# Cross-attention scores with zero-padded queries over all 128 partitions, products for the maxima in pairs, and the first maxima moved into the stage before

## The chip, the cores and the metric

The kernel runs on one core of a Trainium2 chip. The metric is the device time of one execution in microseconds (us). Engines in the text: PE is TensorE (matrix products), DVE is VectorE, ACT is ScalarE, POOL is GpSimd, and SP is the engine that issues most DMAs. Engines run their own instruction streams in order and meet through semaphores.

## The reference

Eight batches (B = 8) of 256 tokens (S) of width 128 (D) attend to 1601 context vectors (K), twice, with a small layer after each attention. Cut to what matters:

```python
# layer 0: one head of width 128, all 1601 keys, no mask
x = x + tanh(g_xattn[0]) * softmax((layernorm(x) @ W + b) @ ctx.T) @ ctx
x = x + tanh(g_ffn[0]) * ternary_linear(round_to_8_bits(layernorm(x)))
# layer 1: 16 heads of width 8, masked keys
q = layernorm(x) @ w_q + b_q ; k = ctx @ w_k + b_k ; v = ctx @ w_v + b_v
s = q_h @ k_h.T / sqrt(8)            # per head; masked keys get a large negative number
x = x + tanh(g_xattn[1]) * (softmax(s) @ v_h) @ w_o
x = x + tanh(g_ffn[1]) * mixture_of_8_experts(layernorm(x))   # top 2 of 8, hidden 688
```

In the second attention the kernel computes only the last 400 keys (TAIL) if the mask allows it: a flag, made from the mask, chooses between a slow general branch (never taken with these inputs) and the fast branch.

## The kernel before, in words

The work runs in four stages: the first attention with its 8-bit layer (about 0 to 235 us of the span), the second attention (about 235 to 525 us), the output projection and the router (to about 575 us), and the experts with the way back (to the end).

**First attention.** A loop over rounds, one per batch; `round_(b)` on PE (L1530) and on DVE (L1079) handles the scores of batch b, the products of batch b-1 and the 8-bit layer and the queries of batch b-2 and b-3, interleaved in an order written out by hand. After the loop come `round_(B - 1)` to `round_(B + 2)`, which drain the pipeline: less and less work, in a chain that passes from DVE to POOL (a power for the inverse root, L556 and L562) to DVE to PE and back. Between the loop and `round_(B - 1)` PE multiplies `bad` by ones (L1583), DVE makes `flag` of it (`set_flag`, L1074), and PE waits for the flag (L1584).

Queries and keys are split by POOL into three bf16 parts each (`split`, L564) and saved to DRAM (`save_queries`, `save_keys` on SP). There they lie as 6 products of parts per component, so a bf16 product over 48 rows (6 x 8) gives a head's scores nearly exactly.

**Second attention.** `load_aug` (L429, SP) brings one half (4 of 8 pairs of heads) of the queries and keys of a batch into `qaug` and `kaug`: even heads in partitions 0 to 47, odd heads in 64 to 111, one more row with the mask (48 and 112), and three rows (49 to 51 and 113 to 115) with the parts of the negated maximum, which `load_max` (L442) fills by six DMAs per batch. Each half takes six DMAs.

Two products are made of them:
- `scores2` (L1649): 128 queries against 400 keys over 49 partitions, for the row maxima alone. A batch has 32 such units (2 query tiles x 16 heads). DVE reduces each to one maximum per query (`maximum2`, L1196). The banks of PSUM for it are a ring of three.
- `scoresT` (L1663): the transposed scores, keys on the output partitions. One step h makes four matmuls of 52 partitions x 256 queries: two key tiles for each head of a pair, the even head from partitions 0 to 51, the odd head from 64 to 115. ACT exponentiates the 1024 columns (L810), and PE multiplies them with the values (`weigh`, L1678: per step 4 products of 256 columns, 32 output partitions each, in fp32, which the trace shows as 8 matmuls).

A batch is `body(b)` (L1709): 16 steps; a step is `scores2`, `scoresT`, `scores2`, then `weigh` of five steps before. The `scores2` of a step are for the next batch (and from step 11 on for the one after it, its first 10 units: `EARLY`). In steps 6 and 7 `back` (L1694) transposes the previous batch's result; after step 11 `maxT` (L1657) transposes the 32 maxima, `split_max` (L1202, DVE, four operations) makes three bf16 parts of them, and `load_max` writes these into `qaug`.

Batch 0 has no batch before it, so a ramp (L1727 to L1732 on PE, L1235 to L1240 on DVE) makes its 32 maxima, `maxT`, `split_max` and the first 10 maxima of batch 1 before `body(0)`. SP issues the first `load_aug` after it has waited until all queries and keys are saved (L425 to L427) and for the flag.

Of the kernel before, what the change touches and what calls it, by code (L numbers as in the profile page):

```python
# [42 lines left out]
def build(nc, x, ctx_tiles, ctx_cols, mask, mask_head, mask_tail, w_first, w_rest, packed, we, out):  # L43
# [11 lines left out]
    H = 16  # L55
# [17 lines left out]
    RA = RM + 3  # L73
# [14 lines left out]
    with stack:  # L88
# [53 lines left out]
        low, high = sb("low", [128, 14400]), sb("high", [128, 29000])  # L142
# [24 lines left out]
        probs8 = two.take([128, 8, 4 * S])  # L167
        two.at = max(two.at, at_mask + (NT * (T0 - 1) + 3) // 4 + (NT * (TAIL + 1) + 3) // 4 + NT * TAIL // 2 + 8)
# [5 lines left out]
        qaug_words = [q.rearrange("p h s -> p (h s)").bitcast(fp32) for q in qaug]  # L174
        vaug = [two.take([TP, 4, H, 32]) for p in range(2)]
# [163 lines left out]
        class Ring:  # L339


            def __init__(self, b, off=0):
                self.off, self.k = off, 0
                if isinstance(b, int):
                    self.base = (0 if b < 0 else RAMP if b == 0 else RAMP + (QT * H + 3) * b - 2 if b < B - 1 else
                                 RAMP + (QT * H + 3) * (B - 1) - 2 - EARLY)
                else:
                    self.base = b * (QT * H + 3) + (RAMP - 2)
# [6 lines left out]
            def bank(self, k):  # L355
                return RING[(k + self.off) % 3]

# [11 lines left out]
        def _(sp):  # L369
# [26 lines left out]
            def round_(b, p, cur, prev, prev2, tiles, cols):  # L396
# [3 lines left out]
                if prev2:  # L400
                    save_queries(b - 2, p)
# [3 lines left out]
                if cur:  # L405
                    save_keys(b, p)

# [9 lines left out]
            with sp.Fori(1, B // 2 - 1) as i:  # L417
# [6 lines left out]
            sp.wait_ge(maskrow_saved, 16)  # L424
# [3 lines left out]

            def load_aug(m, p, c):  # L429

                pairs, loaded = slice(4 * c, 4 * c + 4), aug_loaded[c][p]
                row = maskrow_dram[m:m + 1, :] if isinstance(m, int) else maskrow_dram[ds(m, 1), :]
                for r in range(2):
                    lo = 64 * r
                    sp.dma_start(qaug[p][lo:lo + RS, pairs, :],
                                 of_parts(q_dram, m).rearrange("(h r d) g q -> r (d g) h q", d=DH, r=2)[r, :, pairs, :]).then_inc(loaded, 16)
                    sp.dma_start(kaug[p][lo:lo + RS, pairs, :],
                                 of_parts(k_dram, m).rearrange("(h r d) g q -> r (d g) h q", d=DH, r=2)[r, :, pairs, :]).then_inc(loaded, 16)
                    sp.dma_start(kaug[p][lo + RS:lo + RM, pairs, :],
                                 row.unsqueeze(1).to_broadcast([1, HP // 2, TAIL])).then_inc(loaded, 16)  # L440

            def load_max(n, p):  # L442
                sp.wait_ge(nm_ready, n + 1)
# [51 lines left out]
            with sp.Else():  # L495
                for m in range(2):
                    load_aug(m, m, 0)
                    load_aug(m, m, 1)
                load_max(0, 0)
# [25 lines left out]
        def _(pool):  # L525
# [21 lines left out]
            for p in range(2):  # L547
                nc.gpsimd.memset(qaug_words[p], ONES).then_inc(consts2_ready, 1)
# [48 lines left out]
            for b in range(1, 5):  # L597
                round_(b, b % 2)
            for i in order.loop(2, B // 2 - 1, 16):
# [300 lines left out]
        def _(dve):  # L900
# [178 lines left out]
            def round_(b, p):  # L1079
# [23 lines left out]
                if nxt:  # L1103
                    drain_xnT(b + 1)
                if prev2:
# [37 lines left out]
            set_flag()  # L1143
            for b in range(B - 1, B + 2):
                round_(b, b % 2)
# [47 lines left out]
            with dve.Else():  # L1193
                fast = Tally(dve, dve_fast)

                def maximum2(ring, p, u):  # L1196
                    n, k = ring.take()
                    dve.wait_ge(ring_filled, n + 1)
                    at = H * (u // 2 % QT) + HP * (u % 2) + u // 4
                    nc.vector.tensor_reduce(nm[p][:, at:at + 1], ring.bank(k)[:, 0:TAIL], AX.X, ALU.max, negate=True).then_inc(ring_drained, 1)  # L1200

                def split_max(ring, p):  # L1202

                    n, k = ring.take()
                    dve.wait_ge(ring_filled, n + 1)
                    src = ring.bank(k)[0:H, 0:S]
                    fast.link(nc.vector.tensor_copy(nmpart[p][:, 0, :], src))
                    nc.vector.tensor_tensor(nmres, src, nmpart[p][:, 0, :], ALU.subtract).then_inc(ring_drained, 1)
                    dve.wait_ge(ring_drained, n + 1)
# [791 lines left out]
```

## Time and profile before

| what | value |
|---|---|
| time, median of 3 runs (lowest to highest) | 760.06 us (757.04 to 760.48) |
| time of the profiled execution / its span | 760.97 us / 759.2 us |
| mean granted TensorE clock, share of full | 0.734 |
| busy in the span: PE / DVE / ACT / POOL | 640.0 / 400.4 / 264.0 / 116.8 us |
| DMA moved | 45.05 MB, mean 59 GB/s |

The span runs from the first to the last instruction; 1.8 us of the time lie outside of it. A matmul's end is modelled and matmuls overlap, so PE's busy time says where PE works, not how fast; the starts of successive matmuls say that. The granted clock has two levels here, 1.0 (2.4 GHz) and 0.50 (1.2 GHz); a number between them is a stretch with some of both.

### The profile page before, as it was taken

To read this page: it belongs to the slowest core of one execution; us is meant where nothing else is said; L and a number is where in the kernel's file an instruction comes from. 1 tells how busy PE (TensorE), PEld (TensorE's weight loads), DVE (VectorE), ACT (ScalarE), POOL (GpSimd) and SP (SyncE) were. 2 spreads that over 40 slices of the span, in tenths; PEclk is the share of its full clock that TensorE was granted. 3 is DMA by queue.
4 is the path that set the end of the run, shared out by engine and by line. 5 is a ranking of instruction groups with operands and counts; after the bars stand their busy time and mean duration, and the time that the engine had idled before them with its cause. 6 is when DMAs were issued, how large, how long until landed. Compare 5 with 4: busy or idle time off the path is not lost.

```text
span 759.2 us, 9999 instructions
## 1 busy us (share of the span) xinstructions
PE 640.0 (84%) x3206; PEld 306.3 (40%) x3206; DVE 400.4 (53%) x949; ACT 264.0 (35%) x389; POOL 116.8 (15%) x174
## 2 busy tenths in 40 slices
PE   3779888986742899999999999997634799999988
PEld 1455655664430133333333333224522444444446
DVE  1677876664751966656565665201668922222223
ACT  1331443332300055554555545553201432222211
POOL 1631433123422000000000000001320200000021
PEclk9889999998965555555555555555556999999999
DMA  7252324440113211111111111210000002211101
GB/s 260 82 213 80 117 87 121 141 141 22 49 58 85 47 28 29 28 29 43 42 29 27 28 28 29 78 42 0 1 0 0 0 1 71 105 58 58 58 1 56
DMA packets 31013, 45.05 MB, mean 59 GB/s; under 512 B 3064, under 2 KB 27264, under 8 KB 29824
## 3 DMA queue, kind: packets, MB, share of 16 engines
q1 hardware_dynamic: 30256, 40.76, 17.1%
q10 hardware_dynamic: 720, 3.83, 1.4%
q8 instruction: 20, 0.33, 0.2%
q14 instruction: 17, 0.14, 0.1%
HBM read 35.26 MB, written 9.12 MB: 58 GB/s over the span
## 4 chain that ended last, share of the span: by engine, by line
PE 53%; issue 22%; DVE 15%; DMA 3%; ACT 2%; POOL 2%; SPq 1%; DVEq 0%; POOLq 0%; ACTq 0%
PE PS L1689 17%; PE PS L1654 8%; PE PS L1474 6%; PE PS L1674 6%; PE PS L1439 4%; PE PS L1699 2%; DVE low L1200 2%; PE PS L1901 2%; DMA high<-in_mask_head_dram 2%; DVE high L975 2%; ACT low L708 1%; PE PS L1459 1%; PE PS L1816 1%; PE PS L1519 1%; SPq L447 1%
## 5 line engine op out<-in xcount | busy, mean ns | idle before, releaser
L1200 DVE TENSOR_REDUCE low<-PS 128x1 f32<-128x400 f32 x256 | 132.2, 566 | 77.4 <-PE PS L1654 77.3
L810 ACT ACTIVATE high<-PS 100x1024 f32<-100x1024 f32 x128 | 127.2, 1023 | 82.2 <-PE PS L1674 82.1
L1689 PE MATMUL PS<-high 100*32 100x256 f32 x1024 | 137.3, 633 | 0.9 <-ACT low L800 0.6
L1654 PE MATMUL PS<-high 49*128 49x400 bf16 x256 | 119.9, 522 | 14.7 <-DMA high<-mask_rows 12.6
L1674 PE MATMUL PS<-high 52*128 52x256 bf16 x512 | 111.3, 410 | 1.0 <-DMA high<-low 1.0
L1654 PEld LDWEIGHTS PS<-high 49*128 49x128 bf16 x256 | 29.9, 118 | 112.6 <-DVE low L1200 76.0
L1383 DVE TENSOR_TENSOR high<-PS,high 128x512 f32<-128x512 f32 x40 | 27.7, 692 | 77.2 <-PE PS L1860 77.2
L1439 PE MATMUL PS<-low 128*128 128x512 f32 (+1 forms) x128 | 55.2, 579 | 7.2 <-DVE flag L1077 5.8
L1474 PE MATMUL PS<-low 128*128 128x256 f32 (+1 forms) x208 | 55.5, 427 | 0.9 <-issue 0.9
L1689 PEld LDWEIGHTS PS<-high 100*32 100x32 f32 x1024 | 26.7, 140 | 54.6 <-issue 47.5
L873 ACT ACTIVATE high<-PS 128x512 f32<-128x512 f32 x40 | 23.9, 597 | 69.3 <-PE PS L1856 69.2
L1474 PEld LDWEIGHTS PS<-low 128*128 128x128 f32 (+1 forms) x208 | 43.4, 215 | 7.8 <-issue 1.0
L623 POOL TENSOR_TENSOR high<-high,zero 100x512 f32<-100x512 f32 x8 | 8.3, 1040 | 225.3 <-PE PS L1689 225.2
L1856 PE MATMUL PS<-high,low 128*128 (+1 forms) x80 | 41.7, 602 | 1.1 <-ACT high L864 1.1
L939 DVE TENSOR_REDUCE nmax<-PS 128x1 f32<-128x1601 f32 (+1 forms) x16 | 29.1, 1820 | 24.0 <-PE PS L1439 24.0
L1439 PEld LDWEIGHTS PS<-low 128*128 128x128 f32 x128 | 26.4, 217 | 36.4 <-issue 28.0
L1842 PE MATMUL PS<-high,low 128*128 128x512 f32 x80 | 40.9, 592 | 0.0
L1860 PE MATMUL PS<-high,low 128*128 (+1 forms) x80 | 40.9, 592 | 0.0
L1674 PEld LDWEIGHTS PS<-high 52*128 52x128 bf16 x512 | 32.1, 116 | 18.9 <-issue 8.6
L800 ACT ACTIVATE low<-PS 128x256 f32<-128x256 f32 x32 | 12.3, 385 | 72.1 <-PE PS L1689 72.1
L1459 PE MATMUL PS<-ident,low 128*128 128x128 f32 (+1 forms) x208 | 31.0, 282 | 4.5 <-ACT low L708 3.1
L716 ACT ACTIVATE low<-PS,nmax 128x1601 f32<-128x1601 f32 x16 | 25.5, 1593 | 26.3 <-DVE nmax L939 26.3
(209 smaller groups left out, 752.8 us busy)
## 6 DMA issues: line engine op xcount, KB each, us to landing
low<-in_experts_dram SPq DMA_DIRECT2D x8, 1080.0 KB, 5.0
low<-in_ctx_tiles_dram SPq DMA_DIRECT2D x8, 832.0 KB, 5.7
low<-in_ctx_cols_dram SPq DMA_DIRECT2D x8, 800.5 KB, 5.6
high<-k_parts SPq DMA_DIRECT2D x32, 150.0 KB
high<-q_parts SPq DMA_DIRECT2D x32, 96.0 KB
high<-in_mask_head_dram ACTq DMA_DIRECT2D x1, 2400.0 KB, 12.9
k_parts<-high SPq DMA_DIRECT2D x8, 300.0 KB, 5.5
k_parts<-high SPq DMA_DIRECT2D x8, 200.0 KB, 5.3
```

The lines of the kernel that those rows point to most:

```text
L810: nc.scalar.activation(probs8[0:TP, h % 8, :], ST[h % 2][0:TP, :], ACT.Exp).then_inc(P_ready, 1)
L939: nc.vector.tensor_reduce(nmax[:, ds(u, 1)], S_ps, AX.X, ALU.max, negate=True).then_inc(max_done, 1)
L1200: nc.vector.tensor_reduce(nm[p][:, at:at + 1], ring.bank(k)[:, 0:TAIL], AX.X, ALU.max, negate=True).then_inc(ring_drained, 1)
L1439: last = nc.tensor.matmul(S_ps[:, lo:hi], projT[p][:, 128 * q:128 * q + 128], ctxT[p][:, lo:hi], start=True, stop=True)
L1459: last = nc.tensor.transpose(bank_[0:rows, 128 * n:128 * n + 128], prob[q][:, 128 * t:128 * t + rows], ident[:, :])
L1474: last = nc.tensor.matmul(O_ps[:, 0:S], ctxN[p][0:rows, t, :], probT[0:rows, t, :], start=t == 0, stop=t == KT - 1)
L1654: nc.tensor.matmul(claim(ring)[:, 0:TAIL], qaug[p][64 * r:64 * r + RM, pair, 128 * q:128 * q + 128], kaug[p][64 * r:64 * r + RM, pair, :], ...
L1674: last = nc.tensor.matmul(ST[h % 2][:, 512 * r + S * n:512 * r + S * n + S], kflat[p][rows, key:key + LW], qaug[p][rows, pair, :], start=T ...
L1689: last = nc.tensor.matmul(PV[32 * j:32 * j + 32, :], vaug[p][:, t, h, :], probs8[0:TP, slot, at:at + S], start=t == 0, stop=t == 3)
L1842: nc.tensor.matmul(bank[4 + p], wexp[p][:, at:at + 128], hid[k], start=c == 0, stop=False).then_inc(hid_used, 1)
L1856: nc.tensor.matmul(bank[k], wexp[p][:, 128 * c:128 * c + 128], rhs, start=True, stop=True).then_inc(a_filled, 1)
L1860: nc.tensor.matmul(bank[2 + k], wexp[p][:, at:at + 128], rhs, start=True, stop=True).then_inc(b_filled, 1)
```

## The change

The diff does four things.
- The queries in `qaug` get an own block of 256 columns for each head of a pair: `[128, 8, 2, 256]` instead of `[128, 8, 256]`. The even head's block is zero in the partitions of the odd head and the other way round; POOL writes ones and then blanks the other side with three `affine_select` per buffer (`blank_queries`), after rounds 1 and 2. The three parts of the maximum move to partitions 125 to 127, for both heads. `scoresT` is now two matmuls per step, each over all 128 partitions and 512 columns (both heads at once), instead of four of 52 partitions and 256 columns. `load_max` is three DMAs instead of six.
- In `body` the two `scores2` of a step stand side by side before `scoresT` (an even and an odd head: partitions 0 to 48 and 64 to 112), where `scoresT` stood between them.
- The first batch's 32 maxima, `maxT`, `split_max` and the 10 early ones stand before the flag's branch. 17 units on PE (15 on DVE) are spread between the steps of the first attention's last rounds, which are written out in one list; the others follow it. SP issues `load_aug` for batches 0 and 1 after its loop, before `round_(B - 2)`, and saves queries one round later (`b - 3`).
- The product for the flag and `set_flag` move into `round_(B - 1)`; PE waits for the flag only before the branch.

```diff
-    RA = RM + 3
+    RN = 125
-        qaug = [two.take([128, HP, S], bf16) for p in range(2)]
+        qaug = [two.take([128, HP, 2, S], bf16) for p in range(2)]
...
             def load_max(n, p):
                 sp.wait_ge(nm_ready, n + 1)
-                for r in range(2):
-                    for c in range(3):
-                        row = 64 * r + RM + c
-                        sp.dma_start(qaug[p][row:row + 1, :, :], nmpart[p][HP * r:HP * r + HP, c, :]).then_inc(nm_loaded[p], 16)
+                for c in range(3):
+                    row = RN + c
+                    sp.dma_start(qaug[p][row:row + 1, :, :, :].rearrange("p h r s -> p (h r) s"),
+                                 nmpart[p][:, c, :]).then_inc(nm_loaded[p], 16)
...
+            sp.wait_ge(maskrow_saved, 16)
+            sp.wait_ge(consts2_ready, 6)
+            for p in range(2):
+                sp.wait_ge(k_saved[p], 48)
+                sp.wait_ge(q_saved[p], 48)
+                load_aug(p, p, 0)
+                load_aug(p, p, 1)
             round_(B - 2, 0, True, True, True, True, False)
             round_(B - 1, 1, True, True, True, False, False)
-            save_queries(B - 2, 0)
-            save_queries(B - 1, 1)
+            for b in range(B - 3, B):
+                save_queries(b, b % 2)
+            load_max(0, 0)
...
+            def blank_queries(p):
+                order.link(nc.gpsimd.memset(qaug_words[p], ONES))
+                nc.gpsimd.affine_select(out=qaug_sides[p][:, :, 0, :], in_=qaug_sides[p][:, :, 0, :], compare_op=ALU.is_ge, fill=0.0,
+                                        base=RM - 1, pattern=[[0, HP], [0, S // 2]], channel_multiplier=-1)
...
-            pe.wait_ge(bad_ready, 1)
-            pe.wait_ge(projT_ready, B)
-            nc.tensor.matmul(M_ps[0:1, 0:3], ones_col[:, :], bad[:, :], start=True, stop=True).then_inc(bad_filled, 1)
+            round_(B - 1, 1)
...
+            queries(B - 3)
+            pe.wait_ge(consts2_ready, 6)
+            transposes(B - 1, 1, B, 0)
+            units(2)
+            quantised_T(B - 2)
+            product(B - 1, 1, 0, KT // 2)
+            units(1)
+            linear(B - 2)
+            product(B - 1, 1, KT // 2, KT)
+            units(2)
+            back_O(B - 1)
...
+            queries(B - 1)
+            units(QT * H - 17)
+            maxT(ramp, 0)
+            for u in range(EARLY):
+                scores2(ramp, 1, 1, u)
+            pe.wait_ge(x1_ready, B)
+            pe.wait_ge(y_read, B)
             pe.wait_ge(flag_ready, 1)
-            for b in range(B - 1, B + 3):
-                round_(b, b % 2)
...
                     for n in range(2):
                         key = pair * TAIL + TP * (2 * (h % 2) + n)
-                        for r in range(2):
-                            rows = slice(64 * r, 64 * r + RA)
-                            last = nc.tensor.matmul(ST[h % 2][:, 512 * r + S * n:512 * r + S * n + S], kflat[p][rows, key:key + LW],
-                                                    qaug[p][rows, pair, :], start=True, stop=True)
+                        last = nc.tensor.matmul(ST[h % 2][:, 2 * S * n:2 * S * n + 2 * S], kflat[p][:, key:key + LW],
+                                                qaug[p][:, pair, :, :].rearrange("p r s -> p (r s)"), start=True, stop=True)
...
-                        if units:
-                            scores2(ring, *units[0])
+                        for unit in units:
+                            scores2(ring, *unit)
                         scoresT(b, p, h)
-                        if units:
-                            scores2(ring, *units[1])
                         weigh_step(b, p, h, prev)
```

## Rows read from the trace of the kernel before

**Rows 1.** Page, 40 slices of the span: granted clock, tenths of full speed.
```profile
PEclk9889999998965555555555555555556999999999
```
**Rows 2.** Busy time per stretch: length, PE, PEld, DVE, ACT, POOL (instructions), clock, DMA share, GB/s.
```profile
94.60:118.00 23.40, 20.42 (x93) 14.26 (x93) 16.25 (x41) 8.47 (x15) 7.89 (x12) 0.93 0.39 117
243.90:267.50 23.60, 20.24 (x45) 4.16 (x45) 22.11 (x47) 0.00 (x0) 0.00 (x0) 0.50 0.25 55
270.50:482.20 211.70, 211.70 (x1514) 70.43 (x1510) 123.56 (x258) 112.10 (x131) 6.24 (x6) 0.50 0.12 30
526.00:530.00 4.00, 3.91 (x16) 3.24 (x16) 1.42 (x6) 1.85 (x6) 0.83 (x4) 0.50 0.00 0
530.10:533.40 3.30, 1.22 (x10) 1.02 (x9) 2.05 (x11) 0.76 (x3) 0.90 (x2) 0.99 0.00 0
```
**Rows 3.** Timeline, one step: start, length, engine, line, shapes, count, idle before.
```profile
289.75 0.51 PE L1654 MATMUL PS<-high 49*128 49x400 bf16 x1
289.76 0.72 PE L1674 MATMUL PS<-high 52*128 52x256 bf16 x3
...
290.62 1.08 PE L1689 MATMUL PS<-high 100*32 100x256 f32 x8
...
291.64 0.51 PE L1654 MATMUL PS<-high 49*128 49x400 bf16 x1
```
**Rows 4.** Timeline, steps of the last batch, without units.
```profile
499.08 0.61 PE L1674 MATMUL PS<-high 52*128 52x256 bf16 x4
...
500.63 1.12 PE L1699 MATMUL PS<-ident,low 128*128 128x128 f32 x4
...
501.68 0.61 PE L1674 MATMUL PS<-high 52*128 52x256 bf16 x4
```
**Rows 5.** Groups of instructions, 270 to 482: count, busy us, mean ns, idle before.
```profile
L1200 DVE TENSOR_REDUCE low<-PS 128x1 f32<-128x400 f32 x211 | 110.3, 567 | 62.1 <-PE PS L1654 62.1
L810 ACT ACTIVATE high<-PS 100x1024 f32<-100x1024 f32 x107 | 106.5, 1023 | 42.2 <-PE PS L1674 42.2
```
**Rows 6.** Timeline, end of the first attention and the ramp.
```profile
228.23 0.60 DVE L1019 TENSOR_SCALAR high<-x_sb,mvC,rstdC 128x128 f32<-128x128 f32 x2 [1.17 <-POOL rstdC L562]
...
230.10 1.22 PE L1510 MATMUL PS<-high,rest_sb 128*128 128x256 f32 x2 [0.52 <-DVE high L1025]
...
240.86 0.62 SPq L439 DMA_DIRECT2D high<-mask_rows  x1
...
243.92 0.84 PE L1654 MATMUL PS<-high 49*128 49x400 bf16 x3 [12.60 <-DMA high<-mask_rows]
...
244.47 15.49 DVE L1200 TENSOR_REDUCE low<-PS 128x1 f32<-128x400 f32 x32 [14.42 <-PE PS L1654]
...
260.01 0.60 PE L1660 MATMUL PS<-ident,low 128*16 128x128 f32 x2 [0.93 <-DVE low L1200]
...
262.30 4.04 SPq L447 DMA_DIRECT2D high<-low  x6
...
267.55 0.61 PE L1674 MATMUL PS<-high 52*128 52x256 bf16 x4 [0.37 <-DMA high<-low]
```
**Rows 7.** Busy time per stretch, PE alone: the round with the flag.
```profile
164.90:192.30 27.40, 20.31 (x94) 0.88 0.21 70
```
**Rows 8.** Groups of POOL's instructions: count, busy us, mean ns, idle before.
```profile
L548 POOL MEMSET high<- 128x1024 f32 x2 | 1.9, 962 | 0.0
L528 POOL TENSOR_SCALAR_AFFINE_SELECT ident<-ident 128x128 f32<-128x128 f32 x1 | 0.3, 294 | 0.2 <-POOL ident L527 0.2
```
**Rows 9.** Timeline of SP's queue, one half of `load_aug`: first and last issue.
```profile
292.61 0.32 SPq L435 DMA_DIRECT2D high<-q_parts  x1
...
295.32 0.64 SPq L439 DMA_DIRECT2D high<-mask_rows  x1
```
**Rows 10.** Timeline, start of the last batch and end of the second attention.
```profile
489.52 0.61 PE L1674 MATMUL PS<-high 52*128 52x256 bf16 x4 [0.63 <-DMA high<-low]
...
525.39 0.06 DVE L1251 MEMSET dve_slot<- 128x1 f32 x1
```

More of the change, by code:

```diff
@@ L140, in take @@
                 return v
[L142 removed]
+        low, high = sb("low", [128, 14400]), sb("high", [128, 29200])
         one = Carver(low)
@@ L167, in build @@
         probs8 = two.take([128, 8, 4 * S])
+        vaug = [two.take([TP, 4, H, 32]) for p in range(2)]
         two.at = max(two.at, at_mask + (NT * (T0 - 1) + 3) // 4 + (NT * (TAIL + 1) + 3) // 4 + NT * TAIL // 2 + 8)
@@ L1233, in body @@
                     return ring
-                ramp = Ring(-1, 1)
-                for u in range(QT * H):
-                    maximum2(ramp, 0, u)
-                split_max(ramp, 0)
-                for u in range(EARLY):
-                    maximum2(ramp, 1, u)
                 body(0, 0, False, True, True)
@@ L1580, in _, with claim @@
                 round_(2 * i + 2, 0)
-            pe.wait_ge(bad_ready, 1)
-            pe.wait_ge(projT_ready, B)
-            nc.tensor.matmul(M_ps[0:1, 0:3], ones_col[:, :], bad[:, :], start=True, stop=True).then_inc(bad_filled, 1)
+            round_(B - 1, 1)
+            def claim(ring, ahead=True):
+                n, k = ring.take()
+                behind = ring.behind(k) if ahead else 0
+                if not (isinstance(n, int) and n <= behind):
+                    pe.wait_ge(ring_drained, n - behind)
+                return ring.bank(k)
@@ new lines, in scores2, with maxT @@
+            def scores2(ring, n, p, u):
+                if u % H == 0:
+                    pe.wait_ge(aug_loaded[u // H][p], half(n, p, 96, 96))
+                pair, q, r = u // 4, u // 2 % QT, u % 2
+                nc.tensor.matmul(claim(ring)[:, 0:TAIL], qaug[p][64 * r:64 * r + RM, pair, r, 128 * q:128 * q + 128],
+                                 kaug[p][64 * r:64 * r + RM, pair, :], start=True, stop=True).then_inc(ring_filled, 1)
+            def maxT(ring, p):
+                at = claim(ring, False)
+                for q in range(QT):
+                    last = nc.tensor.transpose(at[0:H, 128 * q:128 * q + 128], nm[p][:, H * q:H * q + H], ident[:, :])
+                last.then_inc(ring_filled, 1)
@@ new lines, in _, with units @@
+            ramp = Ramp()
+            def units(n):
+                for _ in range(n):
+                    scores2(ramp, 0, 0, ramp.k)
+            queries(B - 3)
+            pe.wait_ge(consts2_ready, 6)
+            transposes(B - 1, 1, B, 0)
+            units(2)
+            quantised_T(B - 2)
+            product(B - 1, 1, 0, KT // 2)
+            units(1)
+            linear(B - 2)
+            product(B - 1, 1, KT // 2, KT)
+            units(2)
+            back_O(B - 1)
+            units(2)
@@ L1584, in _ @@
+            tokens_c(B - 2)
+            units(2)
+            queries(B - 2)
+            units(2)
+            quantised_T(B - 1)
+            units(1)
+            linear(B - 1)
+            units(3)
+            tokens_c(B - 1)
+            units(2)
+            queries(B - 1)
+            units(QT * H - 17)
+            maxT(ramp, 0)
+            for u in range(EARLY):
+                scores2(ramp, 1, 1, u)
+            pe.wait_ge(x1_ready, B)
+            pe.wait_ge(y_read, B)
             pe.wait_ge(flag_ready, 1)
-            for b in range(B - 1, B + 3):
-                round_(b, b % 2)
@@ L1640, in _ @@
             with pe.Else():
[L1641 to L1661 removed]
                 def scoresT(b, p, h):
                     if h == 0:
[L1666 removed]
+                        pe.wait_ge(nm_loaded[p], half(b, p, 48, 48))
                     if not (isinstance(b, int) and b == 0 and h < 2):
@@ L1725, in body @@
                     return ring
-                ramp = Ring(-1, 1)
-                for u in range(QT * H):
-                    scores2(ramp, 0, 0, u)
-                maxT(ramp, 0)
-                for u in range(EARLY):
-                    scores2(ramp, 1, 1, u)
                 body(0, 0, False, True, True)
```

159 lines of the change are left out of this document (95 added, 64 removed).

## The prediction

> **What bounds the kernel now.** First the slices of the page: PE's clock stands at or near full speed in the first attention and in the experts, and at half for the whole second attention, slices 13 to 30 [rows 1]. Then busy time by stretch: from 270.5 to 482.2 us PE is busy in every one of 211.7 us, DVE in 58%, ACT in 53%, and the granted clock is 0.50 without a break, 1.2 GHz [rows 2]. So PE alone sets the time there, at the lower of its two levels. Then the timeline of one step: it starts at 289.75, its `weigh` at 290.62, the next step at 291.64, 1.89 us in all [rows 3]. Sixteen of them, two `back` of 1.05 [rows 4] and one `maxT` (0.52 by the same reckoning: 2 x 0.21 of stream and a switch) make a batch of 32.8 us.
>
> The step comes apart like this. A first `scores2` and the `scoresT` start within 10 ns of each other [rows 3], as they use different halves of the array; each half streams 400 + 2 x 256 = 912 columns, 0.76 us at 1.2 GHz. `weigh` streams 8 x 256 columns of fp32, four products side by side, 0.85 us (like the 4 transposes of `back`, which take 1.05 with a switch). That leaves 0.11 us where PE goes from half-array to quarter-array products (0.87 - 0.76) and 0.16 where it goes back (1.02 - 0.85); from a full-array product to a half-array one it is 0.20 [rows 4]. I call these switches.
>
> Two stretches before it are bound otherwise. The ramp: PE waits 12.6 us for `load_aug`, then DVE reduces 32 units in 15.49 us, 0.48 each, and 5.25 us pass from the issue of the maxima's DMAs to `body(0)` at 267.55 [rows 6]. And the flag's round lasts 27.4 us, an earlier round 23.4 [rows 2, 7].
>
> **The change, part by part.**
>
> *The flag.* PE no longer stands still between the loop and the last round: -4.0 us, the difference of the two [rows 2, 7]. Cover: the round trip to DVE now lies beside the last round's products. If it isn't covered there, 0.
>
> *The ramp.* The units need `load_aug` of batch 0, which SP now issues right after its loop, ahead of the last two rounds of 23 us each, so the 12.6 us wait goes. Of the chain of the last rounds, the queries of batch 7 start at 230.10 [rows 6]; 4.0 earlier by the flag, that is 226.1. Fifteen maxima of 0.48 are inserted in DVE's list before that point, 7.2 us. DVE has waits there like the 1.17 us for POOL's power [rows 6], four of that size or larger and some of 0.5 to 0.8 us for PE, so most are covered; between 0 and 7.2 us I take 2: about 228. What is left is 17 units, 8.2 us, to 236.5; from the last maximum to the maxima's DMAs 2.35 us (244.47 + 15.49 to 262.30), to 238.9; three issues instead of six at 0.67 each, 2.0, and 1.2 to land, to 242.1. The ten early maxima take 4.8 us from 238.9 and hold PE to 243.7; then PE reads the flag and enters the branch, which had been hidden in the 12.6 us: 0 to 3 us, I take 1.3. `body(0)` at 245, against 267.55: -22.5 together, so -18.5 for the ramp. SP's other work, saving batch 7's queries, stands ahead of `load_max` and is done near 237. If no maximum hid, -13; if all did, -21.
>
> *POOL.* The blanking is a memset of 2048 words (twice the 0.96 us) and three `affine_select` of 1024, by the 0.29 us for 128 and the slope of the memsets 1 to 2.4 us each [rows 8]: 5 to 9 us per buffer, in rounds 1 and 2, where POOL is busy for a third of a round (7.89 of 23.4 us [rows 2]). The second can delay `rstd_c` behind it by up to 3 us. The two memsets of `qaug` at the start go. 0, bounds -1 and +3.
>
> *The steps.* Pairs now stream 400 columns at once (0.33 us at 1.2 GHz), `scoresT` streams 2 x 512 columns through the full array (0.85), `weigh` is unchanged (0.85), and there are three switches instead of two. At 1.2 GHz that is 2.04 + 0.42 = 2.46 us, slower than 1.89. At 2.4 GHz the streams are 1.02.
>
> So the clock decides. What the trace shows of it: PE at 0.50 although busy without a gap, for 211.7 us in which the products are 49*128, 52*128 and 100*32, parts of the array side by side, with a `back` of full shape twice a batch; also in the ramp, with 49*128 alone [rows 2, 3]. And 128*128 products that had kept PE busy for 3.91 of 4.00 us from 526.0 were followed by 3.3 us at 0.99, so 2.4 GHz, from 530.1 on [rows 2]. In the first attention, all full shapes, PE is busy only 87% of the time and mostly at full clock, 0.93 [rows 2]. So idle time is not what keeps the second attention slow; the shape of the products is what differs. The change turns `scoresT`, 0.85 of about 2.46 us, into the full shape; `weigh` and the pairs stay as they are, and the first five steps of `body(0)` have no `weigh`, so well over half of their stream is full-shape. No row shows a mix like this at either level. I take it that the clock rises.
>
> At 2.4 GHz a step is 1.02 us of stream and three switches, which cost 0.21 if they scale with the clock and 0.46 if they don't; I take 0.32, so 1.34. A batch: 16 x 1.34 = 21.4, two `back` 1.1, `maxT` 0.3. Now SP's queue comes close: six issues of a half take 3.35 us [rows 9], landing took 2.4 more (241.48 to 243.92 [rows 6]), 5.8 in all, and from the `scoresT` that frees a half to the first unit that needs it there are three to four steps, 5 us: a stall of 0.8, twice a batch. Sum 24.4 us. DVE needs 19.1 (58% of 32.8), ACT 17.4, so neither binds [rows 2, 5].
>
> Seven batches of 24.4 make 170.8; less 3.8 for five steps that lack `weigh` (batch 0, 0.5 each) and five that lack units (batch 6, 0.26 each): 167. Before, they took 222.0, from 267.55 to 489.52 [rows 6, 10]. The last batch took 35.9 [rows 10], 26.9 for 16 steps of 1.55 and two `back` [rows 4], 9.0 for the tail (five `weigh`, two `back` and their drains, of which some 6 are stream). It has no units, so ACT binds it at 17.4; the tail loses half of its stream, 6.0 is left: 23.4. Change: -55 - 12.5 = -67.5.
>
> **Sum** against the profiled execution's own 760.97 us (0.1% above the median of the runs): -4.0 - 18.5 - 67.5 = -90.0, so 671 us. Of the steps' term the lower bound is DVE's 19.1 a batch (-102), the upper is unscaled switches and 2.5 us of stalls, 27.6 a batch (-42). With the ramp's bounds: 634 to 701.
>
> The Trainium skill, TensorEngine Tiling (Array Packing), Key Properties, says that changing the tiling mode drains TensorE, which speaks against this change: it adds a mode to each step. The trace agrees, with 0.11 to 0.20 us a switch; the sum has them.
>
> **The rivals.**
>
> *The clock stays at 1.2 GHz: slower.* The padding then only doubles PE's stream for `scoresT`. A batch is 16 x 2.46 + 2.1 + 0.52 = 42.0 us, +9.2, seven times +64; the last batch's step goes from 1.55 to 1.99, +7. With -22.5 from the start: 809 us (790 to 825). It decides from a step of about 2.06 us on, where the losses of the batches eat the 22.5. For it: PE was already always busy, and more than half of a step's stream keeps its split shapes. Against: the only full-shape stretches that are this dense got the clock.
> The Trainium skill, TensorE: Matmul & The Clock Gate, Part 1, has the clock follow how busy PE has been. By that rule padding changes nothing, since PE was busy throughout, and the time would be this rival's; but by it the clock should have been high before, and the trace shows 0.50 at 100% busy, so it doesn't hold for these shapes.
>
> *The clock comes and goes.* If the mix suffices in some stretches only, half of the steps at either level give (671 + 809) / 2 = 740 (701 to 785).
>
> *The ramp doesn't get shorter,* since the maxima only move from one DVE list to another and the chain of the last rounds takes all 15: +5.5 on the forecast, 677. This is inside the forecast's range.
>
> *SP becomes the bound:* landings of 5 us instead of 2.4 would stall each half by 3.4 instead of 0.8, 5.2 a batch, 36 us: 707. For it: the DMAs' windows shrink by a quarter. Against: DMA engines are 12% busy [rows 2]. I count it in the case of 740.
>
> **How the numbers follow.** The clock rises and stays: 0.66, at 671, own range 640 to 701. It comes and goes, or SP binds: 0.13, around 740. It stays low: 0.21, at 809. Runs of this kernel tell 0.5%, about 4 us, from no change. Faster: the first case and nearly all of the second, 0.78; slower: the third, less a little in which the switches cost less than thought, 0.20; the same 0.02. The range takes in the first two cases and the lower edge of the third: 640 to 795.
>
> **What would show it.** In the profile after: the granted clock near 1.0 from the first steps of `body(0)` to its end (if 0.50, the rival); 256 `scoresT` matmuls of 128*128 with 512 columns; a pair of units that start within some 10 ns; a step of 1.3 to 1.4 us; the first `scoresT` near 245 us; no idle PE before the last round of the first attention. A batch far above 24.4 us at full clock would show a wait that I sized too small: on a half of `load_aug`, on `load_max`, or on DVE behind `split_max`.

## The result, and the profile after

The changed kernel takes 698.53 us (median of 4 runs, 694.95 to 701.09) against 758.55 us of the kernel before: a ratio of 0.922, 95% interval 0.914 to 0.929. Timed again (run e5 below) it is 0.919 (0.913 to 0.925). The forecast was 671 us: the direction and the main mechanism came true, but 60 of the 90 us came. The profiled execution after took 700.91 us, its span is 699.2 us.

The page's slices of the granted clock, to be held against [rows 1]: the second attention now runs at the upper level, and the low slices that are left (14 and 15, 28 to 30) are the end of the first attention with the ramp, and the way from the second attention to the experts.

```profile
PEclk9798889999998659999999999985559999999999
```

Busy time by stretch (length, PE, PEld, DVE, ACT, POOL, clock, DMA), the same columns as [rows 2]: the long middle of the second attention, and the last batch.

```profile
270.00:435.00 165.00, 150.67 (x1255) 44.46 (x1270) 119.27 (x249) 107.37 (x127) 6.24 (x6) 0.99 0.15 39
436.00:461.00 25.00, 22.93 (x210) 6.54 (x214) 2.20 (x7) 20.51 (x25) 0.00 (x0) 1.00 0.24 90
```

PE was busy without a gap at 0.50; now it is busy 91% at 0.99. Part of the gap is the record: this trace lacks 28 of the 256 `scoresT` products, and most of them show as a gap of 0.16 us, "issue". In e5, where none lacks, PE is busy for 154.81 of 165 us (266 to 431), 94%. The rest is real: PE has begun to wait for others.

One step in the middle, in the manner of [rows 3] (L1671 is `scores2`, L1778 `scoresT`, L1793 `weigh` in the changed kernel): 1.39 us from pair to pair, of which 0.28 are the pair, 0.53 `scoresT` and 0.58 `weigh`; it was 1.89.

```profile
317.60 0.34 PE L1671 MATMUL PS<-high 49*128 49x400 bf16 x2
317.88 0.60 PE L1778 MATMUL PS<-high 128*128 128x512 bf16 x2
318.41 0.64 PE L1793 MATMUL PS<-high 100*32 100x256 f32 x8
318.99 0.34 PE L1671 MATMUL PS<-high 49*128 49x400 bf16 x2
```

Four marks of PE's and DVE's timeline divide the time, as [rows 6, 10] did: the queries of batch 7, the first `scoresT`, the first `scoresT` of the last batch, and the end of the second attention.

```profile
244.52 1.22 PE L1581 MATMUL PS<-high,rest_sb 128*128 128x256 f32 x2 [0.16 <-DVE high L1067]
...
262.43 0.63 PE L1778 MATMUL PS<-high 128*128 128x512 bf16 x1 [0.33 <-issue]
...
440.39 0.60 PE L1778 MATMUL PS<-high 128*128 128x512 bf16 x2 [0.15 <-DMA high<-low]
...
466.08 0.06 DVE L1322 MEMSET dve_slot<- 128x1 f32 x1
```

| stretch | before | forecast | after |
|---|---|---|---|
| start to `body(0)` | 267.55 | 245 | 262.43 |
| seven batches | 221.97 | 167 | 177.96 |
| last batch and tail | 35.87 | 23.4 | 25.69 |
| the rest of the time | 235.58 | 235.6 | 234.83 |

The columns add up to 760.97, 671 and 700.91 us. Of the 29.9 us that are missing, 17.4 lie ahead of the second attention, 11.0 in the seven batches, 2.3 in the last; the rest gave back 0.8.

**Where the 17.4 us went.** The starts of PE's score products (L1439 before, L1510 after) give the rounds of the first attention. Up to round 2 the two kernels are within 1 us (56.41 and 57.26). From there the changed kernel falls behind: 7.0 us in the first half of round 2, 5.7 in that of round 3, 2.2 in rounds 4 and 5. At the scores of round 6's second half it is 15.8 us late (180.53 against 164.76). Those of round 7's second half are 11.8 late (203.92 against 192.14), so the flag gave its 4.0; from there to `body(0)` the ramp gave 16.9 (58.51 us against 75.41) of the forecast 18.5. So 15.8 of the 17.4 us are lost in the rounds. The timelines of DVE and POOL in round 2 of the changed kernel show why:

```profile
59.90 2.22 DVE L1021 TENSOR_SCALAR amax<-amax 128x2 f32<-128x2 f32 x1
62.16 0.17 DVE L1022 RECIPROCAL qscale<-amax 128x2 f32<-128x2 f32 x1
62.35 0.94 DVE L1023 TENSOR_SCALAR qscale<-qscale 128x2 f32<-128x2 f32 x1
63.33 1.01 DVE L1024 TENSOR_SCALAR dscale<-amax,rest_sb 128x2 f32<-128x2 f32 x1
64.26 1.30 DVE L1026 TENSOR_SCALAR high<-high,qscale 128x128 f32<-128x128 f32 x2
...
59.41 0.94 POOL L605 TENSOR_TENSOR high<-high 128x400 bf16<-128x400 f32 x1
60.29 1.81 POOL L575 MEMSET high<- 128x2048 f32 x1
62.17 1.10 POOL L576 TENSOR_SCALAR_AFFINE_SELECT high<-high 128x1024 f32<-128x1024 f32 x1
63.23 1.09 POOL L578 TENSOR_SCALAR_AFFINE_SELECT high<-high 128x1024 f32<-128x1024 f32 x1
64.39 1.09 POOL L580 TENSOR_SCALAR_AFFINE_SELECT high<-high 128x1024 f32<-128x1024 f32 x1
```

An operation on two columns takes 2.22 us, and it ends at 62.12, 0.02 after POOL's memset (62.10). The next `tensor_scalar` rows end at 63.29, 64.34 and 65.56; the three selects end at 63.27, 64.32 and 65.48. L1021 came while POOL's last operation of `split` (L605) was running, and it stayed held through the memset, which POOL began 0.39 us after it. L1023 and L1024 came during a select and end with it; the reciprocal between them, beside a select too, keeps its 0.17. Some of this was there before: L1021's counterpart (L979) takes 0.48 us in the kernel before and ends with `split`.

```profile
59.06 0.48 DVE L979 TENSOR_SCALAR amax<-amax 128x2 f32<-128x2 f32 x1
...
58.56 0.95 POOL L569 TENSOR_TENSOR high<-high 128x400 bf16<-128x400 f32 x1
```

Where POOL is out of its way, in batch 7's round (L1021 at 234.47 in the changed kernel), the operation takes 0.17. So the quantisation of round 2, on the chain to PE's next product, takes 4 us longer. PE then waits, and afterwards runs at the lower clock: 5.46 us for twelve products that take 2.83 in the kernel before, which is the first of these two rows.

```profile
66.48 2.83 PE L1474 MATMUL PS<-low 128*128 128x256 f32 x12 [0.86 <-issue]
...
71.44 5.46 PE L1545 MATMUL PS<-low 128*128 128x256 f32 x12 [4.83 <-issue]
```

The Trainium skill, SBUF — State Buffer, Who interferes with whom, has this as a rule: a fast-mode operation of DVE and any of GpSimd's share a port pair, and whoever issues first keeps the other out for the whole instruction. The rows agree: the `tensor_scalar` rows end within 0.1 us of POOL's.

### The profile page after: what moved, and what is told of

The parts are those of the page before. It is cut to its first block, busy times and chain, and to the rows that moved or that the text cites. A ratio compares the mean times of both kernels' runs of the same rounds, so it can differ in the third digit from the quotient of the medians.

```text
span 699.2 us, 9371 instructions
## 1 busy us (share of the span) xinstructions
PE 572.6 (82%) x2922; PEld 283.7 (41%) x2950; DVE 409.9 (59%) x949; ACT 263.5 (38%) x389; POOL 124.8 (18%) x180
## 4 chain that ended last, share of the span: by engine, by line
PE 41%; issue 25%; DVE 19%; DMA 5%; SPq 4%; ACT 3%; POOL 2%; DVEq 0%; POOLq 0%; ACTq 0%
PE PS L1545 9%; PE PS L1778 6%; PE PS L1793 6%; DMA high<-mask_rows 4%; PE PS L1510 4%; PE PS L1671 4%; DVE low L1194 3%; PE PS L1997 2%; PE PS L1530 2%; DVE high L1017 2%; DVE qscale L1023 1%; PE PS L1590 1%; SPq L436 1%; SPq L434 1%; ACT low L750 1%
## 5 line engine op out<-in xcount | busy, mean ns | idle before, releaser
L1793 PE MATMUL PS<-high 100*32 100x256 f32 x1024 | 81.4, 392 | 0.9 <-ACT low L842 0.6
L1778 PE MATMUL PS<-high 128*128 128x512 bf16 x228 | 72.7, 391 | 5.8 <-issue 4.5
L1671 PE MATMUL PS<-high 49*128 49x400 bf16 x256 | 57.8, 368 | 17.7 <-DVE low L1194 10.3
L1545 PE MATMUL PS<-low 128*128 128x256 f32 (+1 forms) x208 | 62.1, 464 | 4.8 <-issue 4.8
L1545 PEld LDWEIGHTS PS<-low 128*128 128x128 f32 (+1 forms) x208 | 48.1, 238 | 13.5 <-issue 5.0
L1510 PE MATMUL PS<-low 128*128 128x512 f32 (+1 forms) x128 | 50.3, 538 | 1.4 <-ACT low L758 0.8
L1671 PEld LDWEIGHTS PS<-high 49*128 49x128 bf16 x256 | 15.9, 94 | 74.5 <-DVE low L1194 62.8
L1793 PEld LDWEIGHTS PS<-high 100*32 100x32 f32 x1024 | 20.9, 108 | 55.1 <-issue 47.6
L1510 PEld LDWEIGHTS PS<-low 128*128 128x128 f32 x128 | 24.7, 204 | 27.4 <-issue 25.0
L750 ACT ACTIVATE low<-PS 128x512 f32<-128x512 f32 x48 | 27.4, 597 | 19.9 <-PE PS L1530 19.9
L725 POOL TENSOR_TENSOR high<-low,zero 128x512 f32<-128x512 f32 x8 | 8.3, 1040 | 136.0 <-ACT low L925 129.7
```

The lines of the kernel that those rows point to most:

```text
L750: nc.scalar.activation(probT[:, lo:hi, 128 * q:128 * q + 128], bank_.rearrange("p (t q) -> p t q", q=128), ACT.Copy).then_inc(drained, 1)
L1510: last = nc.tensor.matmul(S_ps[:, lo:hi], projT[p][:, 128 * q:128 * q + 128], ctxT[p][:, lo:hi], start=True, stop=True)
L1545: last = nc.tensor.matmul(O_ps[:, 0:S], ctxN[p][0:rows, t, :], probT[0:rows, t, :], start=t == 0, stop=t == KT - 1)
L1671: nc.tensor.matmul(claim(ring)[:, 0:TAIL], qaug[p][64 * r:64 * r + RM, pair, r, 128 * q:128 * q + 128], kaug[p][64 * r:64 * r + RM, pair, ...
L1778: last = nc.tensor.matmul(ST[h % 2][:, 2 * S * n:2 * S * n + 2 * S], kflat[p][:, key:key + LW], qaug[p][:, pair, :, :].rearrange("p r s -> ...
L1793: last = nc.tensor.matmul(PV[32 * j:32 * j + 32, :], vaug[p][:, t, h, :], probs8[0:TP, slot, at:at + S], start=t == 0, stop=t == 3)
```

## The experiments

The runs e1 to e4 were timed on one chip, e5 to e8 on another; e9 is a single run. Ratios to the kernel before are uncertain by 1%, so the single edits are judged by their stages and only e6 by its time. Between the two profiles of the changed kernel the first `scoresT` moves by 3.5 us, rounds 2 to 5 by 0.2, so the rounds tell more than that mark. Times of the rounds, in us, from the starts of the score products:

| kernel | round 2, first half | round 3, first half | rounds 2 to 5 | first `scoresT` |
|---|---|---|---|---|
| before | 16.15 | 13.76 | 93.00 | 267.55 |
| changed | 23.14 | 19.44 | 107.91 | 262.43 |
| e5, changed again | 22.32 | 19.07 | 108.11 | 258.91 |
| e1, blanking in a gap | 16.13 | 15.31 | 98.35 | 251.35 |
| e2, blanking in pieces | 18.92 | 16.27 | 101.88 | 253.10 |
| e6, blanking moved on | 16.13 | 15.44 | 94.64 | 245.73 |

**e1: both buffers of queries blanked in POOL's gap after the casts of the mask.**

```diff
+            for p in range(2):
+                blank_queries(p)
             for b in range(1, 5):
                 round_(b, b % 2)
-                if b in (1, 2):
-                    blank_queries(b - 1)
```

> The changed kernel with one edit: both buffers of queries are blanked right after POOL's two mask casts in round 0/1 (POOL is idle there from 43.9 to 54.8 us), not behind the quantisation in rounds 2 and 3. Theory A (a POOL instruction holds DVE's fast element-wise instructions back until it ends: L1021 took 2.22 us instead of 0.48 and ended with the memset): the losses of round 2's first half (+6.9 us) and round 3's (+5.7) go, round 1 may cost 0 to 2 us because the check of the masks runs there; L1545 in round 2 takes 2.8 us instead of 5.5; time about 686 us (683 to 691). Theory B (the rounds are late because SP saves queries a round later and loads in another order): nothing changes, 698 us. Theory C (the delay was the clock's own wandering): the loss stays in part, 692 to 698.

690.63 us (689.16 to 693.87). Theory A's stage is there: round 2 is as before, the second attention starts 11.1 us sooner than in the changed kernel's profile, 7.6 sooner than in e5's. Its time is at the upper end, since the gap was not free. DVE's `tensor_scalar` of the normalisation and the check of the masks ran there, and in their timelines both engines are held (the two operations of L961 take 4.76 us in the kernel before, where only POOL's casts of the mask hold them):

```profile
38.77 6.49 DVE L961 TENSOR_SCALAR low<-x_sb,meanvar,rstd 128x128 f32<-128x128 f32 x2
...
46.55 5.58 DVE L1082 TENSOR_TENSOR high<-high 128x2400 int32<-128x2400 int32 x2 [0.33 <-DMA high<-in_mask_head_dram]
...
47.48 3.39 POOL L580 TENSOR_SCALAR_AFFINE_SELECT high<-high 128x1024 f32<-128x1024 f32 x1
```

The check took 4.09 us in the changed kernel, a select 1.09. Here POOL waits as well, for a DVE operation with two inputs: the select ends at 50.87, 0.95 after the first of the two L1082 (49.92). And the blanking of the values, left in rounds 3 and 4, holds L1023 for 2.53 us in each of them, as in the changed kernel (2.54). Theory B is out: SP's order of saves and loads is unchanged, and 9.6 of the 14.9 us lost in rounds 2 to 5 are back.

**e2: the same place, in pieces.** Each memset and select in eight:

```diff
-                order.link(nc.gpsimd.memset(qaug_words[p], ONES))
+                for h in range(HP):
+                    last = nc.gpsimd.memset(qaug_words[p][:, S * h:S * h + S], ONES)
+                order.link(last)
...
```

> The changed kernel with the blanking left where it is, but each memset and select cut into eight (about 0.3 us each, POOL's total per buffer rises from 5.2 to some 9 us). Theory A1 (exclusive hold for one instruction: a DVE instruction waits for the end of the POOL instruction it meets): each of the seven fast DVE instructions of the quantisation waits at most one piece, so at most 2 us per buffer are lost instead of 5 and 3; time 688 to 695 us. Theory A2 (a shared bandwidth: DVE is slowed as long as POOL runs, in whatever pieces): the loss stays or grows, 698 to 705. Theory B (SP's order): 698.

691.12 us (687.13 to 692.3). POOL works longer (9.4 instead of 5.2 us for the buffer of round 2), DVE is held less: the row of 2.22 us is 1.23, and L1030 takes 0.29 instead of 0.94.

```profile
58.78 1.23 DVE L1028 TENSOR_SCALAR amax<-amax 128x2 f32<-128x2 f32 x1
...
60.24 0.29 DVE L1030 TENSOR_SCALAR qscale<-qscale 128x2 f32<-128x2 f32 x1
...
59.17 2.28 POOL L576 MEMSET high<- 128x256 f32 x8
```

From L1028's start to the end of the quantisation it is 3.2 us; 6.3 in the changed kernel, 2.2 where nothing is blanked beside it (e6). So it is the length of one POOL instruction that counts, not how long POOL works in all: A1, not A2. Rounds 2 and 3 still lose 2.5 to 2.8 us each, more than DVE's 1.0; in round 2 PE waited 2.35 us, and eight of its twelve products ran at the lower clock again (4.51 us for the twelve).

**e3: the transposed scores in halves again.**

```diff
-                        last = nc.tensor.matmul(ST[h % 2][:, 2 * S * n:2 * S * n + 2 * S], kflat[p][:, key:key + LW],
-                                                qaug[p][:, pair, :, :].rearrange("p r s -> p (r s)"), start=True, stop=True)
+                        for r in range(2):
+                            rows = slice(64 * r, 64 * r + RM + 3)
+                            last = nc.tensor.matmul(ST[h % 2][:, 512 * r + S * n:512 * r + S * n + S], kflat[p][rows, key:key + LW],
+                                                    qaug[p][rows, pair, r, :], start=True, stop=True)
...
```

> The changed kernel with its padded buffers, paired units and earlier ramp, but the transposed scores again in two halves of 52 rows side by side (4 products of 52*128 by 256 columns a step; the row of maxima is left out of the scores, which only shifts the exponent). Theory A (the full-array products raise the clock): granted clock 0.50 from the first step to the last, a step of 1.9 us, a batch of 32.8, time about 753 us (745 to 760). Theory B (the pairing of the units or the shorter ramp woke the clock): clock 1.0, a step of 1.15 to 1.25 us or DVE's 19 us a batch, time 665 to 685.

749.7 us (738.71 to 751.32), ratio 0.992 (0.973 to 1.010): the gain is gone. Busy time by stretch:

```profile
265.00:404.00 139.00, 139.00 (x986) 39.48 (x982) 81.06 (x168) 73.79 (x86) 4.16 (x4) 0.50 0.12 31
404.00:422.00 18.00, 15.47 (x174) 5.73 (x173) 13.98 (x30) 11.98 (x15) 0.00 (x0) 0.97 0.22 58
422.00:500.00 78.00, 77.78 (x558) 21.69 (x554) 30.46 (x67) 42.81 (x51) 2.08 (x2) 0.50 0.13 43
```

Theory A holds, but for one stretch of 18 us that no theory named. The clock rose right behind the second `back` of one batch (full-array transposes, L1805), and fell after PE had stood idle for a late half of `load_aug`, as PE's timeline shows:

```profile
403.77 1.12 PE L1805 MATMUL PS<-ident,low 128*128 128x128 f32 x4
404.82 0.34 PE L1671 MATMUL PS<-high 49*128 49x400 bf16 x2
...
420.96 0.45 PE L1671 MATMUL PS<-high 49*128 49x400 bf16 x2 [1.05 <-DMA high<-mask_rows]
```

The fastest of the four runs, 738.71 us, has the highest mean clock (0.768 against 0.745 to 0.749); the kernel before swings likewise (743.51 us at 0.776, 762.02 at 0.740).

**e4: the mask rows from ACT's queue,** two DMAs (`mask_rows`) behind its exponential of the 8th and of the 16th step.

```diff
-                    sp.dma_start(kaug[p][lo + RS:lo + RM, pairs, :],
-                                 row.unsqueeze(1).to_broadcast([1, HP // 2, TAIL])).then_inc(loaded, 16)
+                    if rows:
...
                         nc.scalar.activation(probs8[0:TP, h % 8, :], ST[h % 2][0:TP, :], ACT.Exp).then_inc(P_ready, 1)
+                        if h % 8 == 7 and more:
+                            mask_rows(b + 2, p, h // 8)
```

> The changed kernel with the two mask rows of each half loaded by ACT's queue right after its 8th and 16th exponential of a batch, so SP issues four transfers of a half instead of six. Theory A (PE's two stalls a batch at the halves, 7.3 us in all with as much again of broken pipelining, are SP's issue time): each half is there some 1.1 us sooner, the waits for mask rows go, a batch falls from 26.2 to about 24.5 us, time 687 to 692. Theory B (the landing or the transfers' sizes set it, not the issue): no change, 698. Theory C (four issues a batch on ACT delay its exponentials): 700 to 704.

695.02 us (693.13 to 695.53), between A and B. The seven batches take 173.64 us instead of 177.96 (176.2 to 177.8 in e1, e2, e5 and e7, which leave them alone), a batch 25.3. What PE waits for between 262 and 440 us (in total, times, longest), first in the changed kernel, then here:

```profile
PE PS L1671 <- DMA high<-mask_rows: 7.3, 11, 1.7
PE PS L1671 <- DVE low L1194: 3.9, 7, 0.7
```

```profile
PE PS L1681 <- DVE low L1204: 3.3, 6, 0.5
PE PS L1681 <- DMA high<-k_parts: 3.1, 9, 0.8
```

SP's issue time was more than half of the wait at the halves; the last of the four transfers left, of the keys, is still late by 0.3 us on average. The waits on DVE's reductions stayed (3.9 and 3.3).

**e5: the changed kernel again, as the measure for e6 to e8.**

> The changed kernel itself, unedited, beside the kernel before and the next three on one chip. Every theory: 695 to 701 us, 0.92 of the kernel before; it is the measure for the others, since chips differ by about 0.5%.

696.8 us (693.04 to 698.92) against 756.91 of the kernel before. Its round 2 shows the same 2.22 us on L1021.

**e6: all blanking behind DVE's second normalisation, and e4's edit.**

```diff
                     rstd_c(b - 2)
+                if isinstance(b, int) and b in (2, 3, 4):
+                    pool.wait_ge(xnC_ready, b - 1)
+                    if b < 4:
+                        blank_queries(b - 2)
+                    else:
+                        pool.wait_ge(bad_ready, 1)
+                        blank_values(0)
+                        blank_values(1)
...
```

> The changed kernel with all blanking moved behind DVE's second normalisation of rounds 2, 3 and 4 (POOL idle there for 8 us; DVE then reads PSUM or reduces, and has only small fast operations), and the mask rows on ACT's queue. Theory A (POOL's hold on DVE cost about 4.1 + 3 + 2.4 + 2.4 us in rounds 2 to 5, and the mask rows 0.6 to 1.0 us a batch): rounds 2 to 5 are as fast as in the kernel before, the start of the second attention is about 15 us sooner (near 247 us), a batch takes 25.3 us; time 675 to 682 us. Theory B (most of the delay came from the clock or SP's order, and the edits only shuffle it): 688 or more.

678.81 us (677.77 to 679.84), ratio to the kernel before 0.896 (0.891 to 0.901): 18.0 us below the changed kernel on the same chip, and the best of all. The same DVE instructions as above, now without the blanking beside them; the first still ends with POOL's `split` (L606, 58.22 to 59.16), as in the kernel before:

```profile
58.71 0.47 DVE L1033 TENSOR_SCALAR amax<-amax 128x2 f32<-128x2 f32 x1
...
59.42 0.17 DVE L1035 TENSOR_SCALAR qscale<-qscale 128x2 f32<-128x2 f32 x1
```

And two marks of PE's timeline, batch 7's queries and the first `scoresT`:

```profile
228.22 1.22 PE L1593 MATMUL PS<-high,rest_sb 128*128 128x256 f32 x2 [0.15 <-DVE high L1079]
...
245.73 1.04 PE L1790 MATMUL PS<-high 128*128 128x512 bf16 x2
```

The forecast for them was 228 and 245. Against e5, 13.2 us come ahead of the second attention and 4.9 in the seven batches (172.58 against 177.48). SP's order in the rounds is the changed kernel's, so theory B is out here as well.

**e7: the first batch's maxima all behind the last round,** that is, `units(...)` taken out of the lists of the last rounds and `units(QT * H)` put ahead of `maxT`, on PE and on DVE.

> The changed kernel with all 32 units of the first batch behind the last round instead of 15 of them inside it (both lists); the halves are still loaded early. Theory A (spreading hid most of fifteen reductions of 0.48 us): the queries of batch 7 start 2 to 3 us sooner, the first transposed scores 3 to 6 us later; time +3 to +5 us, so some 702. Theory B (the last rounds' chain takes all fifteen, so the spread moves nothing): no change, 698. Theory C (the spread cost more than it hid): faster by 1 to 3.

701.02 us (700.23 to 702.69), 4.2 above e5. The queries of batch 7 come 2.8 us sooner, the first `scoresT` 5.4 later (264.27). Theory A.

**e8: full-array and half products in turn.** The edit of e3, for odd steps only. The scores of these steps leave out the row of maxima, those of the even steps have it, so the weights no longer fit each other; the kernel serves the timing alone.

> The changed kernel with every second step's transposed scores in two halves of 52 rows (the maxima's row is left out of those scores), the others over all partitions. Theory A (some full-array products in every second step suffice for the upper level): the clock rises within the first batch and stays at 1.00; a pair of steps takes 1.385 + about 1.2; a batch of 24.5 to 26 us, time 685 to 700. Theory B (it comes and goes): mean clock in the second attention 0.6 to 0.9, time 705 to 740. Theory C (every step must have them): 0.50 nearly throughout, time 745 to 755.

693.75 us (691.67 to 698.58). Busy time before and after the clock rose:

```profile
256.70:303.00 46.30, 46.30 (x264) 10.48 (x262) 25.50 (x50) 23.88 (x27) 1.04 (x1) 0.50 0.09 24
304.00:440.00 136.00, 125.00 (x1214) 40.63 (x1212) 101.46 (x214) 93.28 (x112) 5.20 (x5) 1.00 0.16 42
```

Theory A's time, but not its course. For 46 us, full-array products in every second step didn't raise the clock. It rose at 303.8, right behind the first `back` of the stage (302.11), and then the same mix held it at 1.00 to the end, through PE's waits. The other four executions took 691.67 to 694.03 us at a mean clock of 0.883 to 0.889, against 0.872 here, so the low stretch was probably shorter in them; only this one has a trace.

**e9: halves in batches 0 and 1, full-array products from batch 2 on.** The edit of e3 for `b in (0, 1)`, with batches 2 and 3 taken out of PE's loop.

> The changed kernel with the transposed scores of batches 0 and 1 in halves of 52 rows (the maxima's row left out there) and full-array products from batch 2 on, so PE enters batch 2 with a full pipeline and not with the five steps without a weighted sum in which the clock rose before. Theory A (one full-array product of 512 columns in each full step is enough to raise the clock): 0.50 until batch 2's first steps, 1.00 within a few steps of them, before batch 2's own two transposes back; time about 698 + 2 x (33 - 26) = 712 us. Theory B (it takes the dense start or the transposes back): 0.50 through the first six steps of batch 2, 1.00 only from its transposes back (some 10 us later, 715 us), or not at all (750).

714.43 us (one run; 761.13 before). Busy time with halves, in the first full steps, and after:

```profile
261.70:321.70 60.00, 60.00 (x422) 17.18 (x418) 36.89 (x76) 33.57 (x38) 1.04 (x1) 0.50 0.11 29
321.70:329.90 8.20, 8.20 (x40) 1.44 (x38) 3.98 (x8) 3.35 (x4) 0.00 (x0) 0.50 0.23 57
329.90:440.00 110.10, 102.48 (x845) 29.15 (x844) 79.06 (x166) 70.68 (x84) 5.20 (x5) 0.98 0.15 39
```

PE's timeline at the change of shape, and where the clock rose:

```profile
321.26 0.52 PE L1671 MATMUL PS<-high 49*128 49x400 bf16 x2
321.71 1.03 PE L1787 MATMUL PS<-high 128*128 128x512 bf16 x2
...
323.68 0.52 PE L1671 MATMUL PS<-high 49*128 49x400 bf16 x2
...
328.99 1.01 PE L1787 MATMUL PS<-high 128*128 128x512 bf16 x2
329.93 0.64 PE L1803 MATMUL PS<-high 100*32 100x256 f32 x8
```

PE was 100% busy on both sides of 321.7. With halves the clock stayed at 0.50; within the fourth full step it rose (`weigh` falls from 1.08 us to 0.64 at 329.93), before any `back` of that batch (334.65). Theory A, from one run; a full step has two products of 512 columns, not the one that it names. The rows also price the first rival: a padded step at 1.2 GHz takes 2.42 us (321.26 to 323.68), where the prediction had 2.46.

## Why the prediction was right, and where it was not

**The clock: right, and shown to be the cause.** The prediction took shape, not idle time, to be what keeps the second attention slow. e3 undoes the shape alone and loses the gain, e9 switches it on in a running pipeline and the clock follows. Of its evidence one reading was too broad: the first attention's products are nearly, not all, of full shape (in [rows 2]'s stretch some 2.3 of 20.4 us are 128*100, 128*65 or 65*128). The rivals of a low and of a wandering clock fell for this kernel; e3 shows a wandering one for the old shape. The rule of the Trainium skill, TensorE: Matmul & The Clock Gate, Part 1, that the clock follows how busy PE has been, would leave e9's clock where it was at 321.7 us; the row shows otherwise.

**The step: right in kind, 3% low.** 1.385 us against 1.34: three switches cost 0.365 (1.385 less 1.02 of stream), between the prediction's 0.21 and 0.46. Over a batch that is 0.7 us.

**The batch: the stalls were mis-sized.** From `maxT` to `maxT` it is 26.2 us on average ((435.15 - 277.94) / 6) against 24.4. Of the 1.8 us a batch 0.7 are the steps. The other 1.0 are stalls: PE waits for the mask rows (7.3 us in the seven batches) and, behind `split_max`, for DVE to free a bank of the ring (3.9), and a wait for the ring takes a pair of units apart, which costs again. At 331.78 a wait of 0.54 us makes the way from the pair to `scoresT` 1.16 us long (330.89 to 332.05) instead of 0.28. The prediction had 1.6 a batch for all of it, here it is 2.6. e4 shows that more than half of the mask rows' part was SP's queue, as it said; the ring's part it had named as a sign and not counted.

**The last batch: 25.69 against 23.4.** The prediction let ACT bind it at 17.4, its pure work. ACT in fact waits once in four steps for PE's `weigh` before a drain of PV, here 0.90 and 0.68 us, and four steps take 4.81:

```profile
441.63 0.39 ACT L842 ACTIVATE low<-PS 128x256 f32<-128x256 f32 x1 [0.90 <-PE PS L1793]
...
446.44 0.39 ACT L842 ACTIVATE low<-PS 128x256 f32<-128x256 f32 x1 [0.68 <-PE PS L1793]
```

The batch has four such waits (0.90, 0.68, 1.16 and 0.68), 3.4 us; the tail came 1 us shorter than its 6.0.

**The flag: right.** Measured as the prediction did, from the scores of one round's second half to those of the next, the flag's round took 27.38 us (164.76 to 192.14) and now takes 23.39 (180.53 to 203.92): the 4.0 of the forecast.

**The ramp: right, 1.6 us short.** It gave 16.9 of 18.5 us. Without the spread the first `scoresT` comes 5.4 us later (e7), which its rival was priced at (5.5); the spread delays batch 7's queries by 2.8, where the prediction took 2. With the blanking out of the way e6 starts `body(0)` at 245.73, for 245.

**POOL's blanking: this step failed.** The prediction priced it at "0, bounds -1 and +3", with `rstd_c` behind it as the only one to be late. POOL's own queue was indeed free; the prediction costed the work by its length on POOL and looked for who is queued behind it there. The price fell on another engine: 14.9 us in rounds 2 to 5 (107.91 against 93.00), of which e6 gives back 13.3, and the start of the second attention with it. The trace of before had shown the effect. There, one normalisation (L919, 0.58 us in other rounds) takes 4.76 us and ends with POOL's casts of the mask:

```profile
38.56 4.76 DVE L919 TENSOR_SCALAR low<-x_sb,meanvar,rstd 128x128 f32<-128x128 f32 x2
...
40.38 2.85 POOL L596 CAST high<-high 128x3200 bf16<-128x3200 uint8 x1
```

From such a row the danger could have been read: four POOL instructions of 1.1 to 1.8 us in the middle of seven `tensor_scalar` of DVE. L979 above is another, and sits at the very place.

**Its sums.** One is off: the upper bound of the steps, -42, leaves out the 3.8 us of the steps without `weigh` or units. With them seven batches of 27.6 take 189.4, 32.6 less than before, and with the last batch's 12.5 it is -45. Nothing else rests on it.

What stays open: rounds 2 to 5 of e6 are still 1.6 us slower than before, which no run takes apart; and why the shape decides on the clock is not shown, only that it does.

## What to carry to other kernels

Before moving work to an idle engine, lay its instructions beside those of the other engines at that place, not only beside its own queue: look in the old trace for an instruction that takes a multiple of its usual time and ends with one of the engine in question. When a stage is busy without a gap at the lower clock, ask which shape its products have; a costlier product can be the cheaper one if it brings the upper clock. When a bound falls, size the next waits from their chains, not from each engine's pure work.

## What the runs showed of the hardware that was not expected

- POOL and DVE hold each other for whole instructions, in both directions: a `tensor_scalar` on 2 columns took 2.22 us (0.17 with POOL out of its way), a select 3.39 (1.09 otherwise). When POOL has its next instruction ready, the held one can wait for that too, as L1021 did. DVE's `tensor_reduce` from PSUM keeps its 1.8 us beside the selects of e6 (75.38), its reciprocal 0.17 beside a select (62.16).
- A short hold cost more than its length: 4.1 us on DVE became 7.0 in round 2, as PE's clock was low after the wait (twelve products in 5.46 us instead of 2.83).
- At the upper clock the alternating mix of e8 kept the clock for 136 us with PE 92% busy; at the lower one the same mix did not raise it in 46 us at 100%. In this one traced execution the level of the mix depended on where it came from.
